# Graph layer with a three-step group pipeline instead of a two-step one

**Profile.** One profiled execution on the slowest core, in us unless ns is written; L12 is line 12 of the kernel. 1 busy time (PEld: TensorE's weight loads), 2 busy tenths in 40 slices (PEclk: granted clock), 3 DMA queues, 4 the chain that ended last, 5 costly groups with the idle time before them and its releaser, 6 DMA issues.

```text
span 395.4 us, 10154 instructions
## 1 busy us (share of the span) xinstructions
PE 380.1 (96%) x3961; PEld 344.4 (87%) x3961; DVE 298.1 (75%) x671; ACT 142.0 (36%) x260; POOL 81.7 (21%) x81
## 2 busy tenths in 40 slices
PE   8996799999999999999999999999999999999993
PEld 7685589898989999898989999898989999898993
DVE  0687879778696959779595968869595968868495
ACT  2355133424334243423425243423424242433324
POOL 0003400402204040402204050401304050310404
PEclk9899699999999999999999999999999999999998
DMA  6999204442726072352717063262607154222204
GB/s 176 213 208 279 38 20 66 127 115 81 161 74 164 0 165 74 104 134 80 159 44 177 18 151 88 85 154 80 159 15 175 48 136 103 81 81 82 80 3 159
DMA packets 60979, 43.07 MB, mean 109 GB/s; under 512 B 42911, under 2 KB 60833, under 8 KB 60961
## 3 DMA queue, kind: packets, MB, share of 16 engines
q1 hardware_dynamic: 60960, 42.82, 44.9%
HBM read 30.23 MB, written 12.58 MB: 108 GB/s over the span
## 4 chain that ended last, share of the span: by engine, by line
PE 84%; DVE 6%; SPq 5%; DMA 2%; issue 1%; POOL 1%; ACT 0%; POOLq 0%; DVEq 0%
PE turn L989 48%; PE wide L989 24%; PE ps_score L1052 6%; PE wide L1096 5%; SPq L281 2%; DVE xT_lo L662 2%; DMA adj_sb<-in_adj 2%; DVE stats L738 1%; DVE y L729 1%; SPq L278 1%; SPq L263 1%; PE ps_score L1096 0%; SPq L275 0%; SPq L268 0%; DVE probT L676 0%
## 5 line engine op out<-in xcount | busy, mean ns | idle before, releaser
L812 DVE TENSOR_TENSOR xw<-turn,xw_bias 128x385 f32<-128x385 f32 x64 | 35.6, 558 | 57.3 <-PE turn L989 57.3
L375 POOL TENSOR_TENSOR rstd<-var_eps,minus_half 128x4 f32<-128x4 f32 x15 | 15.3, 1021 | 270.5 <-DVE var_eps L749 270.5
L989 PE MATMUL turn<-wo_hi,h_hi 128*128 128x384 f32 x192 | 67.6, 352 | 0.1
L989 PE MATMUL turn<-gw_hi,xT_hi 128*128 128x386 f32 x192 | 65.2, 340 | 0.0
L989 PE MATMUL turn<-gw_lo,xT_hi 128*128 128x386 f32 x192 | 65.2, 340 | 0.0
L989 PE MATMUL turn<-gw_hi,xT_lo 128*128 128x386 f32 x192 | 65.1, 339 | 0.0
L989 PE MATMUL turn<-wo_hi,h_lo 128*128 128x384 f32 x192 | 64.4, 335 | 0.0
L989 PE MATMUL turn<-wo_lo,h_hi 128*128 128x384 f32 x192 | 64.4, 335 | 0.0
L365 POOL TENSOR_TENSOR x_res<-x_res,wo_bias 128x1536 f32<-128x1536 f32 x16 | 56.5, 3536 | 35.4 <-DMA x_res<-in_x 34.9
L989 PE MATMUL wide<-xT_hi,g_hi 128*128 128x512 f32 x144 | 58.4, 405 | 4.3 <-DVE xT_lo L662 4.2
L483 ACT ACTIVATE yT<-wide,u_col 128x512 f32<-128x512 f32 x48 | 32.8, 688 | 78.7 <-PE wide L989 78.7
(11 more groups left out here) (97 smaller groups left out, 561.7 us busy)
## 6 DMA issues: line engine op xcount, KB each, us to landing
x_res<-in_x SPq DMA_DIRECT2D x16, 768.0 KB, 4.6
x_in<-in_x SPq DMA_DIRECT2D x60, 192.0 KB, 4.3
out<-y SPq DMA_DIRECT2D x14, 768.0 KB, 5.7
adj_sb<-in_adj SPq DMA_DIRECT2D x4, 512.0 KB, 8.7
out<-y SPq DMA_DIRECT2D x8, 192.0 KB, 1.9
w_d<-in_L_gnn_W_w SPq DMA_DIRECT2D x6, 192.0 KB, 2.9
y<-in_x SPq DMA_DIRECT2D x4, 192.0 KB, 8.2
gcn_raw<-in_L_gnn_gcn_w SPq DMA_DIRECT2D x1, 576.0 KB, 7.4
```

The source lines that it names most:

```text
L375: pool.tensor_tensor(rstd[:, s, :], var_eps[:, :], minus_half[:, :], ALU.pow).then_inc(ln_step, 1)
L812: dve.tensor_tensor(xw[:, t, 0:D + 1], turn[t][:, 0:D + 1], xw_bias[:, :], ALU.add).then_inc(xw_ready, 1)
L989: mm = pe.matmul(dst, lhs, rhs, start=(k == 0 and n == 0), stop=(k == K - 1 and n == 2))
```

**Old kernel.**

| quantity | before |
|---|---|
| time, median of 3 runs | 399.72 us (399.42 to 400.02) |
| profiled execution, its own time | 397.69 us |
| span of its profile | 395.4 us |
| TensorE busy | 380.1 us, 96% |
| VectorE busy | 298.1 us, 75% |
| ScalarE busy | 142.0 us, 36% |
| GpSimd busy | 81.7 us, 21% |
| DMA | 43.07 MB, mean 109 GB/s |

**Reference program.**

```python
adj = dep_type_matrix != 0
dep_emb = dep_emb_table[dep_type_matrix]
hi_t = einsum('bid,de->bie', h, W1_w[:HID])[:, :, None, :] + einsum('bijd,de->bije', dep_emb, W1_w[HID:]) + W1_b
hj_t = einsum('bjd,de->bje', h, W2_w[:HID])[:, None, :, :] + einsum('bijd,de->bije', dep_emb, W2_w[HID:]) + W2_b
relevance = sum(hi_t * hj_t, axis=-1)
A = softmax(where(adj, relevance, NEG), axis=2)
aggregated = einsum('bij,bjd->bid', A, h)
h_syn = relu(aggregated @ gcn_w + gcn_b)
x = _layernorm(x + h_syn @ Wo_w + Wo_b)
```

**Change tried.** TensorE now does, in the step of group g, y of g, the whole output product of g-2, the aggregation of g-1, the scores of g and the convolution product of g last. The high and low parts of x get two buffers each and those of the aggregation's result one (the last group uses one of x's). The second aggregation bank is a half of the third `turn` bank instead of the scores' bank. VectorE's softmax, ScalarE's exponential, the residual addition and statistics move to the later steps accordingly; the low parts of group 1 come ahead of the copies of group 0, and those of the aggregation behind the statistics. GpSimd starts its residual additions after the first aggregation. At the start, the second weights, the embedding and the type weights are loaded by ScalarE's queue instead of SyncE's, and one of the two warm-up series is gone. Four steps instead of two are unrolled ahead of the loop.

```diff
--- before.py
+++ after.py
@@ -42,7 +42,7 @@
 P = 128
 NEG = -1.0e9
-WARM = (8, 4, 1)
+WARM = (8,)
 EPS = 1.0e-5
@@ -123,8 +123,8 @@
         x_in = sb("x_in", [P, GW // B, F])
         x_res = sb("x_res", [P, 2, T, D])
         xT = sb("xT", [P, 2, K, GW])
-        xT_hi = sb("xT_hi", [P, K, GW], F32R)
-        xT_lo = sb("xT_lo", [P, K, GW], F32R)
+        xT_hi2 = sb("xT_hi", [P, 2, K, GW], F32R)
+        xT_lo2 = sb("xT_lo", [P, 2, K, GW], F32R)
         yT = sb("yT", [P, K, GW])
         xw = sb("xw", [P, T, XC])
         offset = sb("offset", [P, T, S])
@@ -134,8 +134,8 @@
         row_sum = sb("row_sum", [P, T])
         inv_sum = sb("inv_sum", [P, 2, T])
         probT = sb("probT", [P, T, S])
-        h_hi2 = sb("h_hi", [P, 2, K, GW], F32R)
-        h_lo2 = sb("h_lo", [P, 2, K, GW], F32R)
+        h_hi_sb = sb("h_hi", [P, K, GW], F32R)
+        h_lo_sb = sb("h_lo", [P, K, GW], F32R)
         y = sb("y", [P, 2, T, D])
         stats = sb("stats", [P, T, 6])
         mean_var = sb("mean_var", [P, 2, T, 2])
@@ -166,7 +166,12 @@
         ps_score = bank("ps_score")
         HALF = T * S
         agg_pair = [wide[h] for h in range(H)]
-        agg_last = [wide[K - 1][:, 0:HALF], ps_score[:, HALF:2 * HALF]]
+        AGG_TURN = 2
+
+        def h_parts(o):
+            return (xT_hi2[:, 0], xT_lo2[:, 0]) if o == GROUPS - 1 else (h_hi_sb[:, :, :], h_lo_sb[:, :, :])
+
+        agg_last = [wide[K - 1][:, 0:HALF], turn[AGG_TURN][:, 0:HALF]]
         by_graph = lambda m: m.rearrange("p c (t h i) -> p h c t i", h=H, i=S)
@@ -244,11 +249,11 @@
         def steps(eng, step):
-            step(0, 0)
-            step(0, 1)
-            with eng.Fori(0, (GROUPS - 4) // 2) as i:
-                step(i, 2)
-                step(i, 3)
+            for o in range(4):
+                step(0, o)
+            with eng.Fori(0, (GROUPS - 6) // 2) as i:
+                step(i, 4)
+                step(i, 5)
             step(0, GROUPS - 2)
             step(0, GROUPS - 1)
@@ -263,14 +268,8 @@
                     sp.dma_start(x_in[quadrant(q), :, :], x_blocks[g, q]).then_inc(x_loaded, 16)
-            sp.dma_start(emb_sb[:, :], emb).then_inc(emb_loaded, 16)
             for k in range(K):
                 sp.dma_start(w1_d[:, k, :], as_transposed(w1[0:D, :])[:, k, :]).then_inc(w1_loaded[k], 16)
-            for w, b, dst in ((w1, b1, w1_dep), (w2, b2, w2_dep)):
-                sp.dma_start(dst[0:DEP, :], w[D:D + DEP, :]).then_inc(dep_loaded, 16)
-                sp.dma_start(dst[DEP:DEP + 1, :], b.rearrange("(a n) -> a n", a=1)).then_inc(dep_loaded, 16)
-            for k in range(K):
-                sp.dma_start(w2_d[:, k, :], as_transposed(w2[0:D, :])[:, k, :]).then_inc(w2_loaded[k], 16)
             load_x(0)
             sp.dma_start(gcn_raw[:, :, :], as_transposed(gcn_w)).then_inc(gcn_loaded, 16)
             sp.dma_start(xw_bias[:, 0:D], row_on_all(gcn_b)).then_inc(gcn_b_loaded, 16)
@@ -285,6 +284,8 @@
                 sp.dma_start(x_res[:, s, :, :], x_groups[s]).then_inc(res_loaded[s], 16)
+            sp.wait_ge(xT_ready, K)
+            load_x(2)
             sp.wait_ge(flag_ready, 1)
             other_types = sp.value_load(flag[0:1, 0:1], min_val=0, max_val=1)
             with sp.If(other_types > 0):
@@ -306,10 +307,6 @@
                 sp.wait_ge(xT_ready, K * g)
                 load_x(g)
-            def first_load():
-                sp.wait_ge(xT_ready, K)
-                load_x(2)
-
             def load_residual(i, o):
                 g = sp.snap(group(i, o))
@@ -321,17 +318,14 @@
                 sp.wait_ge(ln_ready, T * (g + 1))
                 sp.dma_start(out_groups[g], y[:, o % 2, :, :]).then_inc(out_stored[o % 2], 16)
-            first_load()
-            load(0, 3)
-            load_residual(0, 2)
-            with sp.Fori(0, (GROUPS - 4) // 2) as i:
-                for o in (2, 3):
+            def step(i, o):
+                if 1 <= o < GROUPS - 2:
                     load(i, o + 2)
+                if o >= 2:
+                    load_residual(i, o)
                     store(i, o - 2)
-                    load_residual(i, o + 1)
-            store(0, GROUPS - 4)
-            load_residual(0, GROUPS - 1)
-            store(0, GROUPS - 3)
+
+            steps(sp, step)
             for g in (GROUPS - 2, GROUPS - 1):
                 for t in range(T):
                     if g == GROUPS - 1 and t == T - 1:
@@ -400,31 +394,34 @@
                                            ALU.mult).then_inc(ln_step, 1)
                     steps_done += 3
-            residual(0, 0)
-            residual(0, 1)
-            layer_norm(0, 0)
-            residual(0, 2)
-            layer_norm(0, 1)
-            with pool.Fori(0, (GROUPS - 4) // 2) as i:
-                for o in (2, 3):
-                    residual(i, o + 1)
-                    layer_norm(i, o)
-            residual(0, GROUPS - 1)
+            def step(i, o):
+                if o >= 2:
+                    layer_norm(i, o - 2)
+                residual(i, o)
+
+            pool.wait_ge(h_lo_ready, AGG)
+            steps(pool, step)
             layer_norm(0, GROUPS - 2)
             last_scales(GROUPS - 1)
...
         @block.scalar
         def _(act):
+            for k in range(K):
+                act.dma_start(w2_d[:, k, :], as_transposed(w2[0:D, :])[:, k, :]).then_inc(w2_loaded[k], 16)
+            act.dma_start(emb_sb[:, :], emb).then_inc(emb_loaded, 16)
+            for w, b, dst in ((w1, b1, w1_dep), (w2, b2, w2_dep)):
+                act.dma_start(dst[0:DEP, :], w[D:D + DEP, :]).then_inc(dep_loaded, 16)
+                act.dma_start(dst[DEP:DEP + 1, :], b.rearrange("(a n) -> a n", a=1)).then_inc(dep_loaded, 16)
             for c in range(K):
                 act.wait_ge(turned_w, c + 1)
                 act.activation(w1_e[:, c, :], wide[c][:, 0:D], ACT.Copy).then_inc(w_e_act, 1)
+            act.wait_ge(turned_w, K + 2)
+            act.activation(w2_e[:, 1, 0:D], turn[1][:, 0:D], ACT.Copy).then_inc(w_e_act, 1)
             act.wait_ge(turned_emb, 1)
             act.activation(embT[0:DEP, :], turn[K][0:DEP, P:P + NT], ACT.Copy).then_inc(embT_ready, 1)
             act.wait_ge(dep_done, 1)
             act.activation(w2_e[:, :, D], turn[K][:, D:D + K], ACT.Copy).then_inc(w_e_act, 1)
-            act.wait_ge(turned_w, K + 2)
-            act.activation(w2_e[:, 1, 0:D], turn[1][:, 0:D], ACT.Copy).then_inc(w_e_act, 1)
             def g_high(k):
                 act.wait_ge(g_done, k + 1)
...
@@ -457,11 +456,12 @@
             def x_high(i, o):
                 g = group(i, o)
-                if o >= 1:
-                    act.wait_ge(xw_done, T * g)
+                if o >= 2:
+                    act.wait_ge(xw_done, T * (g - 1))
                 for k in range(K):
                     act.wait_ge(xT_ready, K * g + k + 1)
-                    act.activation(xT_hi[:, k, :], xT[:, o % 2, k, :], ACT.Copy).then_inc(xT_hi_ready, 1)
+                    act.activation(xT_hi2[:, o % 2, k, :], xT[:, o % 2, k, :],
+                                   ACT.Copy).then_inc(xT_hi_ready, 1)
             def result(i, o):
...
@@ -501,32 +501,29 @@
                                    agg_last[h].rearrange("p (t i) -> p t i", t=T),
                                    ACT.Relu).then_inc(h_hi_ready, 1)
-            def first_step():
-                act.wait_ge(uwc_ready, K)
-                for c in range(K):
-                    y_copy(0, 0, c)
-                general_path()
-                x_high(0, 1)
-                exp_scores(0, 0)
-
-                for c in range(K):
-                    y_copy(0, 1, c)
-                act.wait_ge(wo_loaded, 16)
-                act.activation(wo_hi[:, :, :], wo_raw[:, :, :], ACT.Copy).then_inc(wo_hi_ready, 1)
-                h_high(0, 0)
-
             def step(i, o):
                 if o == 0:
-                    first_step()
-                    return
-                if o >= 2:
+                    act.wait_ge(uwc_ready, K)
                     for c in range(K):
                         y_copy(i, o, c)
-                    result(i, o - 2)
+                    x_high(i, 1)
+                    act.wait_ge(const_ready, 3)
+                    for n in range(AP):
+                        edge_test(n)
+                    general_path()
+                    return
+                y_copy(i, o, 0)
+                exp_scores(i, o - 1)
+                for c in range(1, K):
+                    y_copy(i, o, c)
                 if o < GROUPS - 1:
                     x_high(i, o + 1)
-                exp_scores(i, o)
-                h_high(i, o)
+                h_high(i, o - 1)
+                if o == 1:
+                    act.wait_ge(wo_loaded, 16)
+                    act.activation(wo_hi[:, :, :], wo_raw[:, :, :], ACT.Copy).then_inc(wo_hi_ready, 1)
+                else:
+                    result(i, o - 2)
             g_high(0)
             x_high(0, 0)
@@ -537,10 +534,9 @@
```

(204 more changed lines are left out.)

**Predicted.** TensorE was taken to set the time wherever the pipeline is full, busy for all 23.00 us of a steady group's stretch. The terms 1.4 + 7.2 - 2 - 1.2 gave 5.4 us less: 394.3 us, range 389 to 400.

**Outcome.** Faster: a run takes 1.2% less time than it did.

| quantity | before | after |
|---|---|---|
| time, median | 399.57 us (397.31 to 400.02, 4 runs) | 393.83 us (393.72 to 395.42, 4 runs) |
| time, median, later set on one chip | 397.65 us (395.80 to 399.52, 11 runs) | 394.84 us (394.44 to 395.86, 6 runs) |
| profiled execution, its own time | 397.69 us | 395.42 us |
| span of its profile | 395.4 us | 393.6 us |
| TensorE busy | 380.1 us | 377.6 us |

The ratio to the kernel before is 0.9877 (95% interval 0.9832 to 0.9922) in the first set and 0.9930 (0.9902 to 0.9959) in the later one: faster, by 5.7 us and by 2.8 us of medians. The profiled execution of before took 2 us less than its median and that of after 1.6 us more, so their spans are only 1.8 us apart.

What follows compares the result with a forecast made beforehand.

Steps and rivals of the forecast that it cites:

- Start, 5.2 us forecast net: Start of the kernel: 7.2 us to be had, less about 2 us taken back for the first probabilities.
- 7.2 us to be had: Start: low parts formed before group 0's copies and GpSimd held back until the first aggregation is over save 7.2 us.
- 4.6 us idle: Start, three 5 us stretches: TensorE idle 2.53, 1.74 and 0.37 us, 4.6 us in all, counted as gain.
- 2.6 us of clock: Start: TensorE works 3.26 and 4.63 us at clocks of 0.59 and 0.73, losing about 2.6 us, counted as gain.
- 2 us for the first probabilities: Start: first probabilities are turned behind the transposition of group 2, whose input lands late; about 2 us lost.
- Middle, 1.4 us forecast: Steady groups: one boundary between products fewer, as the output product is unsplit; 0.1 us in each of 14 groups.
- End, 1.2 us forecast: End: last aggregation loses the scores as softmax cover and waits for a residual addition of group 14; 1.2 us more.
- The strongest way to a slower kernel: Steady groups: GpSimd's addition delays VectorE's softmax, TensorE waits about 1 us in each of 14; about 408 us; slower 0.13.
- VectorE's slack: Steady group: aggregation's low parts stand behind VectorE's statistics, the convolution product's third tile waits for them; 0.6 us of slack.

**Why the prediction was right.**

**The forecast.** It said 394.3 us, faster, with a range of 389 to 400 us. Measured: 393.83 us against 399.57 us, ratio 0.9877 (0.9832 to 0.9922); in a later set, beside the kernel before at 397.65 us, 394.84 us.

**The main cause is GpSimd's delayed start.** Before, GpSimd's first two residual additions ran from 36.5 to 43.8 us and took the time in which VectorE should form two low parts that TensorE waited for: 7.74 us instead of 1.28 us. With nothing but the one added wait, which starts these additions after the first aggregation, the kernel before took 393.28 us against 397.70 us, and in another set 393.71 us against 397.65 us. That is as much as the whole change gave on the chip of the second set (394.84 us). The other way round, the changed kernel without that wait took 401.06 us. So the prediction named the right place, and gave the credit to two things, the wait and the earlier low parts; the earlier low parts without the wait gain nothing. In the trace of that kernel the addition falls on the edge bias instead, a VectorE operation (3.05 us instead of 0.68 us) ahead of a flag that TensorE's next product waits for. That trace is of its quickest execution (395.77 us); what makes the median 5 us longer wasn't traced.

**The Trainium skill on this.** SBUF — State Buffer, "two separate sides", says that a GpSimd operation that reads SBUF and a VectorE operation with two SBUF inputs exclude each other for a whole instruction, and that GpSimd and a VectorE operation in a 2-port mode do so as well. The traces agree: under a GpSimd addition VectorE operations with two SBUF inputs took 7.81 us for a pair of low parts and 2.18 us and 2.74 us instead of 0.42 us for an offset, and each ended within 0.6 us of an addition's end; a copy from PSUM with one SBUF input kept its 0.56 us. The edge bias has only one SBUF input and was stretched as well, to 3.05 us; by the page it would have to be in a 2-port mode, which no run shows.

**Start, 5.2 us forecast net, 3.3 us found.** The start is the stretch up to the end of the third y product before, and up to the end of the second aggregation after, with the same work done in both but for the warm-up. The prediction took 7.2 us to be had (4.6 us idle, 2.6 us of clock) less 2 us for the first probabilities. The mechanism was right, the size wasn't, and the part that failed is the clock. From 35 to 50 us TensorE's idle time did fall from 4.6 to 1.9 us, at full clock. But the time at half clock in the whole start is 10.2 us in both traces: before 3.4 us near 12 us and 6.8 us around the late low parts, after one stretch from 10 to 20 us, in which the product of the two weights took 8.4 us. It moved and didn't go, so the 2.6 us weren't had. Over the whole start TensorE is idle for 8.9 us before and still 7.2 us after, for there is a new wait of 3.2 us for the type weights, last on ScalarE's queue, which the prediction left out. It is busy for 65.9 us before and 64.4 us after, and the warm-up series that is gone had taken 1.70 us. The 2 us taken back for the first probabilities measured 0.9 us, at an aggregation that had waited 1.0 us for another operand before. The clock of the changed kernel fell during the wait for the type weights, but that wait isn't shown to be the reason: the kernel before with nothing but GpSimd's wait added has no such wait and was at half clock from 9 to 19 us in one trace and for 6.8 us in another. What starts such a stretch stays open.

**Middle, 1.4 us forecast, 2.6 us found.** The reason was right, one boundary less per group as the output product is in one piece (6.25 us instead of 4.91 + 1.77 us), less 0.2 us that the convolution product loses. It is 0.2 us in each of 13 groups instead of the estimated 0.1 us in each of 14.

**End, 1.2 us forecast, 4.1 us found.** The prediction had both waits, for the probabilities and for the residual addition of tile 2; they measured 0.9 and 1.8 us, so even at full clock the end cost 2.5 us, twice the term. It also left out what stands behind them: TensorE's clock fell to half for 3.4 us in the first trace (TensorE is idle 2.5 us longer than before in this stretch and busy 1.6 us longer). In another trace of the same kernel it didn't fall. With the last aggregation in the scores' bank the end took 30.6 us, against 29.0 us before, 31.6 us without and 33.1 us with the fall of the clock.

**The other side.** The strongest way to a slower kernel was that GpSimd's addition falls on VectorE's softmax in each steady group, TensorE waits about 1 us in each, and the time is 408 us. It didn't come: TensorE has no wait between the start and the end, and in the 23 us from 83 us it is busy for all of them and VectorE for 18.02 us, against 18.06 us before. VectorE's slack, estimated at 0.6 us, was enough.

**The sum.** 1.4 + 7.2 - 2 - 1.2 gave 5.4 us, the medians 5.7 and 2.8 us. The agreement with the first is partly luck: the kernel before took 399.57 us there, and 397.70 us (21 runs) and 397.65 us (11 runs) in the later sets. By the two profiles the terms are 3.3 + 2.6 - 4.1 = 1.8 us: the forecast had too much gain at the start, too little loss at the end and too little gain in the middle, and the profiled executions lie 2 us below and 1.6 us above their medians. What moves single executions by over 5 us (the kernel before spans 395.28 to 400.97 us in one set) goes in the main with their mean granted clock, and wasn't traced one by one.

**Open.** The weights back on SyncE's queue gave 395.51 us, no better than the change, although the trace shows the wait of 3.2 us gone; one of 2.2 us for the second weights had come in its place. Which order of the loads would serve best wasn't tried, and the warm-up series that is gone wasn't tested by itself.

**To carry to other kernels.**

When a short VectorE operation takes many times its usual duration, look first at what GpSimd does at that time, and then at where the operation's inputs lie: those with two SBUF inputs were stretched here, a copy from PSUM wasn't, and one with a single SBUF input was. Delaying an addition that nobody needs yet was worth as much here as a new three-step pipeline. Test the one-line part of a large change by itself in the kernel before. Where TensorE is full in the middle, a deeper pipeline buys only boundaries there, and its price stands at the two ends.

**What the runs showed of the hardware.**

Stretches at half clock lasted from 3.4 to 10.2 us in the traces, and their place moved between executions of one kernel: of two traces of the changed kernel one has such a stretch in the end and the other hasn't, for 1.5 us. Executions of the kernel before spanned 395.28 to 400.97 us in one set, with mean clocks of 0.991 and 0.973, so two executions of one kernel can differ by as much as the change that is being judged. A product of 36 matmuls with the same operands' shapes took 6.37 us behind a product on full tiles and 6.56 us behind products on smaller tiles.
